# Moments of the third residual: from sums and squares on two engines to batch statistics on VectorE

**Profiler page.** One profiled execution on the slowest core, in us unless ns is written; L12 is line 12 of the kernel. 1 busy time (PEld: TensorE's weight loads), 2 busy tenths in 40 slices (PEclk: granted clock), 3 DMA queues, 4 the chain that ended last, 5 costly groups with the idle time before them and its releaser, 6 DMA issues.

```text
span 5338.5 us, 175082 instructions
## 1 busy us (share of the span) xinstructions
PE 4477.4 (84%) x78352; PEld 1739.0 (33%) x78352; DVE 2388.4 (45%) x4450; ACT 2227.9 (42%) x2977; POOL 2537.0 (48%) x4107
## 2 busy tenths in 40 slices
PE   3898988889788897888989788897888988888894
PEld 1332333333233332333323233332333323333231
DVE  1236344462544536444363534625345363443526
ACT  2335344353543535444343543535444343443433
POOL 3527346182652727437173461726427274371731
PEclk8999989999898999989999898998999989899896
DMA  4736737365573645737376483655737467373751
GB/s 122 165 106 189 195 105 205 114 178 167 142 213 93 183 138 165 210 95 181 119 191 191 119 213 106 168 163 154 207 99 188 122 176 203 97 184 114 187 160 32
DMA packets 592618, 821.68 MB, mean 154 GB/s; under 512 B 146752, under 2 KB 477312, under 8 KB 591872
## 3 DMA queue, kind: packets, MB, share of 16 engines
q0 software_dynamic: 222720, 471.08, 33.3%
q1 hardware_dynamic: 369152, 339.40, 22.4%
HBM read 400.40 MB, written 134.78 MB: 100 GB/s over the span
## 4 chain that ended last, share of the span: by engine, by line
PE 53%; DMA 13%; POOL 9%; DVE 8%; ACT 8%; SPq 5%; issue 3%; DVEq 0%; POOLq 0%; ACTq 0%
PE psum L501 18%; PE psum L454 12%; DMA near_t<-ti 9%; PE psum L618 8%; PE psum L427 7%; POOL rt L351 5%; PE psum L629 3%; DVE ti L859 3%; SPq L313 3%; PE psum L439 2%; ACT xt L753 2%; DMA normalised<-near_t 2%; POOL acc L370 2%; SPq L283 2%; POOL near_b L363 2%
## 5 line engine op out<-in xcount | busy, mean ns | idle before, releaser
L351 POOL DMA_DIRECT2D rt<-normalised x2688 | 1527.8, 573 | 486.8 <-DMA normalised<-near_t 261.9
L454 PE MATMUL psum<-ft,wab 32*32 32x512 f32 x33792 | 1572.4, 598 | 75.9 <-ACT ft L682 36.9
L501 PE MATMUL psum<-near_t,w 128*32 128x512 f32 x5760 | 1438.2, 604 | 21.2 <-ACT psum L706 8.9
L501 PE MATMUL psum<-near_b,w 128*32 128x512 f32 x5664 | 1441.9, 605 | 2.5 <-issue 2.5
L427 PE MATMUL psum<-rt,w 30*32 30x512 f32 x11264 | 1011.0, 640 | 367.7 <-DVE ti L859 176.9
L363 POOL DMA_DIRECT2D near_b<-fb x1056 | 577.7, 569 | 992.5 <-PE psum L501 941.7
L454 PEld LDWEIGHTS psum<-ft,wab 32*32 32x32 f32 x33792 | 709.7, 105 | 557.7 <-issue 367.3
L859 DVE TENSOR_TENSOR ti<-psum,qt 128x2048 f32<-128x2048 f32 (+1 forms) x176 | 386.1, 2194 | 1106.8 <-DMA near_t<-ti 774.1
L682 ACT ACTIVATE ft<-psum,bcol 128x1024 f32<-128x1024 f32 (+1 forms) x352 | 378.3, 1075 | 819.0 <-PE psum L427 818.6
L629 PE MATMUL psum<-xt,wls 128*128 128x512 f32 x1024 | 620.5, 715 | 107.0 <-ACT yt L742 74.0
L862 DVE TENSOR_TENSOR ti<-psum,ti 128x2048 f32<-128x2048 f32 (+1 forms) x176 | 386.2, 2195 | 675.8 <-PE psum L454 574.0
(11 more groups left out here) (125 smaller groups left out, 3853.6 us busy)
## 6 DMA issues: line engine op xcount, KB each, us to landing
rt<-normalised POOLq DMA_DIRECT2D x2688, 120.7 KB
near_b<-fb POOLq DMA_DIRECT2D x1056, 128.0 KB
near_t<-ti SPq DMA_DIRECT2D x1040, 128.0 KB
xt<-x_dram SPq DMA_DIRECT2D x512, 128.0 KB
normalised<-near_t SPq DMA_DIRECT2D x496, 129.0 KB, 2.8
out_dram<-xt SPq DMA_DIRECT2D x496, 128.0 KB, 5.7
out_dram<-xt SPq DMA_DIRECT2D x16, 112.0 KB, 4.1
normalised<-near_t SPq DMA_DIRECT2D x16, 96.8 KB, 2.4
```

What stands on the lines that cost most here:

```text
L351: pool.dma_start(rt[32 * g:32 * g + 30, 2 * (t % 2) + s % 2, half, 0:GROUPS * PAD - 2], bass.AP(src.tensor, src.offset, [[ROW_N, 10], [1, ...
L454: done = nc.tensor.matmul(psum[32 * c:32 * c + 32, 4 + g, 0:SIDE * n], wab[32 * g:32 * g + 32, int(n == 1), part, dx, :], ft[t % 2][32 * g ...
L501: last = nc.tensor.matmul(bank[rows:rows + 32, :], w2[:, kind, tap, :], ring[:, at:at + 2, dx:dx + SIDE], start=(k == 0), stop=(k == TAPS ...
```

**Starting point.**

- median of 3 runs: 5345.71 us (5340.32 to 5358.7)
- the profiled execution: 5340.32 us, span 5338.5 us, granted clock 0.925
- busy: TensorE matmuls: 4477.4 us (84%)
- busy: VectorE: 2388.4 us (45%)
- busy: ScalarE: 2227.9 us (42%)
- busy: GpSimd: 2537.0 us (48%)
- one image, from one middle stage's end to the next: 2339.7 to 2662.8 us of the span
- mean of one aggregation of 16 pairs' statistics: 0.59 us
- chain that ended last: PE 53%, DMA 13%, POOL 9%, DVE 8%, ACT 8%

**Reference program.**

```python
def _gn(v, G=8, eps=1e-5):
    B_, C_, H_, W_ = v.shape
    g = v.reshape(B_, G, C_ // G, H_, W_)
    m = jnp.mean(g, axis=(2, 3, 4), keepdims=True)
    s = jnp.var(g, axis=(2, 3, 4), keepdims=True)
    return ((g - m) / jnp.sqrt(s + eps)).reshape(v.shape)

def _L2_conv_ref(x, w, b):
    W2 = jnp.stack([jnp.roll(w, o) for o in range(16)])
    y = jnp.einsum('bchw,oc->bohw', x, W2) + b[0]
    y = jnp.where(y >= 0, y, 0.1 * y)
    mn = jnp.min(y, axis=(2, 3), keepdims=True)
    mx = jnp.max(y, axis=(2, 3), keepdims=True)
    return (y - mn) / (mx - mn + 1e-08)

def _L3_conv_ref(uvs):
    u, v = jnp.split(uvs, 2, axis=1)
    left_gate = jax.nn.relu(jnp.sign(jnp.einsum('bkmd,bkd->bkm', u, v.sum(axis=2))))[..., None]
    right_gate = jax.nn.relu(jnp.sign(jnp.einsum('bknd,bkd->bkn', v, u.sum(axis=2))))[..., None]
    return jnp.concatenate([left_gate * u, right_gate * v], axis=1)

x = x + _L0_conv_ref(_gn(x), L0_conv_weight)
x = x + _L1_conv_ref(_gn(x), ...)
x = x + _L2_conv_ref(_gn(x), L2_conv_w, L2_conv_b)
x = x + _L3_conv_ref(_gn(x))
```

**Change tried.** ScalarE's squares and VectorE's row sums go. Instead VectorE runs `bn_stats` on each pair of the new x, one pair behind the addition: between the leaky rectifier of pair k and the addition of pair k stands the statistics instruction of pair k-1. The last pair's stands in step 3, ahead of the moments, which are now one aggregation (`bn_aggr`) and one instruction that turns the variance into the second moment. ScalarE's eviction no longer waits for a square.

```diff
             def y_evicted(t, k):
...
                 need(act, y_added, t * PAIRS + k + 1 - Y_SLOTS)
-                need(act, y_squared, t * PAIRS + k + 1 - Y_SLOTS)
...
-            def y_square(t, k):
-                act.wait_ge(y_added, t * PAIRS + k + 1)
-                nc.scalar.activation(yt[:, k % Y_SLOTS, :].rearrange("p (b w) -> p b w", w=SIDE), blocks(t, 2 * k, 2), ACT.Square,
-                                     accum_out=ysq[:, k:k + 1]).then_inc(y_squared, 1)
...
                     for k in y_pairs(d, part):
                         y_evicted(t, k)
-                    for k in y_pairs(*((d, part - 1) if part else (d - 1, PARTS - 1))):
-                        y_square(t, k)
...
             def y_added_up(t, k):
                 if k == 0:
                     dve.wait_ge(coef2_ready, t + 1)
-                dve.wait_ge(y_used, t * PAIRS + k + 1)
-                y = yt[:, k % Y_SLOTS, :]
-                V.scalar_tensor_tensor(out=y, in0=y, scalar=0.1, in1=y, op0=ALU.mult, op1=ALU.max).then_inc(leaky_made, 1)
-                dve.wait_ge(leaky_made, t * PAIRS + k + 1)
-                V.scalar_tensor_tensor(out=blocks(t, 2 * k, 2), in0=y.rearrange("p (b w) -> p b w", w=SIDE), scalar=cst[:, :],
-                                       in1=blocks(t, 2 * k, 2), op0=ALU.add, op1=ALU.add, accum_out=ysum[:, k:k + 1]).then_inc(y_added, 1)
+                if k < PAIRS:
+                    dve.wait_ge(y_used, t * PAIRS + k + 1)
+                    y = yt[:, k % Y_SLOTS, :]
+                    V.scalar_tensor_tensor(out=y, in0=y, scalar=0.1, in1=y, op0=ALU.mult, op1=ALU.max).then_inc(leaky_made, 1)
+                if k > 0:
+                    dve.wait_ge(y_added, t * PAIRS + k)
+                    V.bn_stats(bn3[:, k - 1, :], blocks(t, 2 * (k - 1), 2)).then_inc(x3_stats, 1)
+                if k < PAIRS:
+                    dve.wait_ge(leaky_made, t * PAIRS + k + 1)
+                    V.scalar_tensor_tensor(out=blocks(t, 2 * k, 2), in0=y.rearrange("p (b w) -> p b w", w=SIDE), scalar=cst[:, :],
+                                           in1=blocks(t, 2 * k, 2), op0=ALU.add, op1=ALU.add).then_inc(y_added, 1)
 
             def y_moments(t):
-                dve.wait_ge(y_added, (t + 1) * PAIRS)
-                V.reduce_sum(mvt[:, 0:1], ysum[:, :], AX.X)
-                dve.wait_ge(y_squared, (t + 1) * PAIRS)
-                link(TAIL, V.reduce_sum(mvt[:, 1:2], ysq[:, :], AX.X))
-                V.tensor_scalar(mvt[:, :], mvt[:, :], 1.0 / (PIXELS // BLOCK), None, ALU.mult).then_inc(stat_ready[3], 1)
+                aggregate(TAIL, t, x3_stats, bn3, mvt[:, :])
+                V.scalar_tensor_tensor(out=mvt[:, 1:2], in0=mvt[:, 0:1], scalar=mvt[:, 0:1], in1=mvt[:, 1:2],
+                                       op0=ALU.mult, op1=ALU.add).then_inc(stat_ready[3], 1)
...
                         if d == 3:
+                            y_added_up(t, PAIRS)
                             y_moments(t)
                             y_groups(t)
...
             def late(t):
-                for k in range(PAIRS):
+                for k in range(PAIRS + 1):
                     y_added_up(t, k)
```

More of the change, by code:

```diff
@@ L121, in build @@
         expo = sb("expo", [P, 2])
-        bnx, bn1 = (sb(n, [P, PAIRS, 6]) for n in ("bnx", "bn1"))
-        ysum, ysq = sb("ysum", [P, PAIRS]), sb("ysq", [P, PAIRS])
+        bnx, bn1, bn3 = (sb(n, [P, PAIRS, 6]) for n in ("bnx", "bn1", "bn3"))
         mvh, gsh, tvh = sb("mvh", [P, 2]), sb("gsh", [P, 4]), sb("tvh", [P, 4])
@@ L160, in build @@
         chain = [sem("chain_head"), sem("chain_tail")]
-        x_stats, x1_stats, y_squared = sem("x_stats"), sem("x1_stats"), sem("y_squared")
+        x_stats, x1_stats, x3_stats = sem("x_stats"), sem("x1_stats"), sem("x3_stats")
         stat_ready, group_ready, var_ready, rstd_ready = (
@@ L804, in late @@
                     y_evicted(t, k)
[L805 to L808, removed]
                 out_half(t)
```

**Forecast.** Neither ScalarE nor VectorE was taken to bound the kernel; TensorE is busy 84% of the span, so only the chain counts. +3 us over 15 images and +5 us after the last made +8 on 5345.7: 5353 us, range 5318 to 5388.

**After the run.** The kernel now needs 1.0% more time.

The changed kernel took 5399.31 us against 5348.26 us before on the same chip (medians of 4 runs each), a ratio of 1.010 with a 95% interval of 1.0074 to 1.0126: 51 us slower. (The median before is 5348.26 us with a fourth run beside the three above.) The time lies above the range of the prediction, 5318 to 5388 us, and clear of the spread of the first three times before, 5340.32 to 5358.7 us, within which it was expected. The profiled execution after has a span of 5412.5 us against 5338.5 us, so the two traces stand 74 us apart, more than the medians do: the one before comes from the fastest execution of its kernel, the one after from the slowest.

The account below looks back on a forecast made before the run.

Parts of the forecast that it names:

- The end of the statistics comes about 0.9 us later: Per image, one more statistics instruction and the aggregate stand where the last squares stood, ending the statistics about 0.9 us later.
- Squares stand ahead of evictions and give back 1 to 2.5 us: Overlapped part of each image: squares directly ahead of ScalarE's evictions, once on the chain itself; removing them returns 1 to 2.5 us.
- The net of +0.2 us an image: Overlapped part: delays of the addition, statistics end and first multiplication, less the squares' credit; +0.2 us times 15 images, +3 us.
- VectorE gains 174 us less accumulator reads of 0.08 us: VectorE's busy time over 256 pairs: one 0.68 us statistics instruction a pair, 174 us, less its accumulator reads of 0.08 us.
- After the last image about 5 us: Nothing overlaps there: first pairs go from 2.18 to about 2.75 us; about 4 us remain, plus 1 us for last statistics and aggregate.
- VectorE runs nearly without gaps in the first steps; a late addition delays GpSimd and the loads, and a late first multiplication costs 0.8 us: First steps of each image: late VectorE releases hit GpSimd's addition ahead of transposed loads, about 0.65 us; late multiplication perhaps 0.8 us.

**Why the prediction was wrong.**

**The main cause.** The kernel became 1.0% slower (51 us) because the moments of the third residual became ready about 1.0 us later in step 3 of each image, with TensorE waiting for them. They stand between the two instructions by which VectorE makes `ti`, its feature tile: a multiplication and, after more matmuls, an addition. Before, two row sums and a scaling (0.49 us) stood behind the multiplication; now the last pair's statistics, the aggregation and one instruction do (1.48 us). TensorE's idle time there went from 1.10 to 2.08 us, and behind the longer idle its granted clock fell from 2.4 to 1.2 GHz for a while in 12 of 15 images, so that the matmuls up to ti's addition took 7.8 or 9.3 us instead of 6.3. Per image this stretch grew by 2.57 us, in 15 images by 39 us. The runs bear it out from both sides. With spare work put ahead of the moments in the kernel before, which delayed TensorE by 0.73 us, it became slower by a ratio of 1.0074 (1.0047 to 1.0101). With all of the change kept, but the moments ready as early as before, it stood at 1.0022 (0.9999 to 1.0045), so the later moments make some 42 of the 51 us (23 to 60 us, estimated from the intervals of the two ratios).

The Trainium skill, page "TensorE: Matmul & The Clock Gate", section "What's actually happening", says that the chip gates TensorE's clock by how busy it has been recently, with two states only. The records here agree on the two states: the only levels are 1.2 and 2.4 GHz, and the same 144 matmuls ran wholly at 2.4 GHz or in part at 1.2.

**"The end of the statistics comes about 0.9 us later": right in size, wrong in price.** It was 0.99 us. The prediction named the instructions and counted them at their own length, 0.9 us an image, 13.5 us in 15. The stretch grew by 2.57 us an image, 39 us in 15. This is the step that failed: a delay on TensorE's path was priced at the same number of microseconds, without asking whether the clock would hold behind a longer wait. The mean granted clock of 0.925 in the kernel before said that it falls somewhere; in this stretch it never did before the change.

**"Squares stand ahead of evictions and give back 1 to 2.5 us": right at its place, wrong for the time.** This is the second step that failed. The net of +0.2 us an image was 0.65 + 0.9 + 0.8 us of losses less this credit, which must then be 2.15 us, or 32 us in 15 images; the middle of 1 to 2.5 us would have made the net 0.6. With the squares taken out of the kernel before and only a constant put in place of their sums, the way from ti of step 2 to the first multiplication of step 3 was 16.0 us instead of 17.3, and in the changed kernel 15.8. But the kernel without squares stood at a ratio of 1.0013 (0.9991 to 1.0036): by its interval at most 5 us came off in all. Where the gain was lost again isn't shown. A shorter piece of the chain was counted as a gain of the whole, and in the sum it hid the losses.

**"VectorE gains 174 us less accumulator reads of 0.08 us": too much.** It gained 98 us. The addition became shorter, 939 ns on average instead of 1151, or 54 us over 256 pairs. After the last image it can be seen why: there the statistics run in time in which VectorE's two-input addition had been held by GpSimd's.

**"After the last image about 5 us": wrong for the same reason.** A pair took 2.20 us there before and takes 2.20 us now, and the part behind the last features took 142.5 us and takes 141.9.

**"VectorE runs nearly without gaps in the first steps; a late addition delays GpSimd and the loads, and a late first multiplication costs 0.8 us": not the cause.** VectorE had gaps there: in the image that the prediction read it was busy for 24.0 and 19.1 us of two stretches of 32 us. The first multiplication of step 2 did come 0.7 us later on average, relative to the step before it. But the kernel with these delays, the missing squares and without the late moments was at 1.0022, so what the delays cost and what the missing squares give back come to at most 0.45% together, and perhaps to nothing.

**What stays open.** The statistics alone, added to the kernel before with the squares kept, cost a ratio of 1.0062 (1.0029 to 1.0094), and step 3 was unchanged in that run. The changed kernel with its moments at the old instant has the statistics without the squares and stood at 1.0022; the two intervals overlap, so it isn't certain that the squares beside them make the difference, nor was it traced how. Where the rest of the loss with the spare work arose, some 16 us beyond the 24 us of its stretch in step 3, isn't known either. Nor was TensorE's clock held by other means, so that the clock enlarges the delay is read from the traces, image by image, and not from a run that changes the clock alone.

**What to carry to other kernels.**

Ask of work that changes engine not only how much there is, but where its last piece stands: a reduction's closing instructions (last statistics, aggregation) are the part that another engine waits for, and here moving them ahead of a long instruction of the same engine took the loss from 1.0% to 0.2%. A wait of TensorE that grew from 1.10 to 2.08 us cost 2.57 us on average here, as the granted clock fell behind it in 12 of 15 images: compare the busy time of the same number of matmuls in that stretch, and its granted clock, over many images. A piece of the chain that becomes shorter need not shorten the whole: 1.3 us less an image in one stretch brought nothing that could be measured. A range that starts at zero is the honest price of such a piece until a run shows more.

**What the runs showed of the hardware.**

A two-input VectorE instruction from SBUF took 0.75 us alone and 1.55 us when GpSimd's addition (1.50 us) had started 0.5 us earlier; started 0.99 us behind GpSimd's, it ended as long after GpSimd's end (0.56 us, against 0.55). A one-input statistics instruction put ahead of it took its usual 0.68 us, and the pair took 2.20 us with it and without.

The Trainium skill, page "SBUF — State Buffer", section "SBUF: two separate sides", says that a VectorE instruction with two SBUF inputs and a GpSimd instruction that reads SBUF exclude each other, whichever starts first holding the shared ports for its whole length. The trace agrees where GpSimd's started first: VectorE's addition ended 0.55 or 0.56 us behind GpSimd's whether it had started 0.50 or 0.99 us behind its start, while the one-input instruction wasn't held. The other order isn't shown here.
